# GpSimd's gathers as straight-line code that reads the resident index table, and an accumulator fill in 25 parts

**Profile.** The page is one execution under the profiler, slowest core; times in us unless marked ns, Lnnn a source line. Parts: engine busy times, 40 slices in busy tenths (PEclk is TensorE's granted clock), DMA queues, the critical chain, the costliest instruction groups (busy, mean ns, idle before and its releaser), DMA issues.

```text
span 4502.0 us, 87350 instructions
## 1 busy us (share of the span) xinstructions
PE 3265.8 (73%) x19078; PEld 2431.3 (54%) x19078; DVE 3551.3 (79%) x6622; ACT 3026.9 (67%) x6621; POOL 3247.0 (72%) x3376
## 2 busy tenths in 40 slices
PE   3777777777777777777757777777777677677775
PEld 2544444444444444444426666666666666666663
DVE  7888888998988898988876667667667676676676
ACT  5777777777777777777765555555556555555555
POOL 1777777777777777777617777777777777777775
PEclk9999999999999999999988888888888888888888
DMA  5777777777777777777653334344333334343335
GB/s 188 193 204 204 204 205 204 206 206 204 205 206 203 205 205 204 206 205 204 184 184 106 109 106 108 106 108 108 105 109 106 106 108 108 106 108 106 108 107 152
DMA packets 373305, 709.91 MB, mean 158 GB/s; under 512 B 83216, under 2 KB 83344, under 8 KB 372768
## 3 DMA queue, kind: packets, MB, share of 16 engines
q1 hardware_dynamic: 265104, 482.27, 35.5%
q0 software_dynamic: 107664, 223.20, 21.6%
HBM read 569.86 MB, written 135.27 MB: 157 GB/s over the span
## 4 chain that ended last, share of the span: by engine, by line
DMA 39%; issue 26%; POOL 16%; DVE 8%; PE 4%; ACT 3%; DVEq 2%; ACTq 1%; POOLq 0%; SPq 0%
DMA gathered<-h,idx 37%; POOL gathered L350 8%; POOL gathered L332 7%; DVE message L749 2%; PE bank L609 2%; DVE idx L747 2%; PE bank L508 1%; ACT message L486 1%; DVE logs L863 1%; ACT start_rows L484 1%; DVEq L713 1%; DVE idx L837 1%; DVE acc L850 1%; DVEq L747 1%; DMA edges<-x_cols 1%
## 5 line engine op out<-in xcount | busy, mean ns | idle before, releaser
L332 POOL DMA_INDIRECT gathered<-h,idx x1664 | 1624.1, 976 | 598.6 <-issue 397.2
L350 POOL DMA_INDIRECT gathered<-h,idx x1664 | 1570.4, 944 | 537.7 <-issue 443.2
L484 ACT ACTIVATE start_rows<-gathered,cut_start 128x128 f32<-128x128 f32 x1664 | 648.9, 390 | 769.8 <-DMA gathered<-h,idx 742.4
L508 PE MATMUL bank<-ident,message 128*128 128x128 f32 x3428 | 602.5, 305 | 322.7 <-DVE acc L759 261.7
L411 ACT ACTIVATE logs<-logs 128x1024 f32<-128x1024 f32 (+1 forms) x418 | 440.3, 1053 | 387.8 <-DVE logs L740 387.8
L508 PEld LDWEIGHTS bank<-ident,message 128*128 128x128 f32 x3428 | 445.7, 158 | 420.7 <-ACT message L416 355.0
L486 ACT ACTIVATE message<-gathered,cut_rest 128x128 f32<-128x128 f32 x1664 | 642.4, 386 | 0.0
L534 PE MATMUL bank<-basis,w 128*128 128x512 f32 x832 | 470.3, 647 | 234.2 <-ACT basis L440 231.2
L609 PE MATMUL bank<-hot,scan_rows 128*128 128x128 f32 x3328 | 560.6, 322 | 0.0
L603 PE MATMUL bank<-ones_bf 1*128 1x128 bf16 x416 | 95.3, 229 | 581.0 <-DVE acc L850 578.4
L740 DVE SCALAR_TENSOR_TENSOR logs<-logs,bank 128x1024 f32<-128x1024 f32 (+1 forms) x418 | 505.2, 1209 | 3.5 <-ACT logs L428 2.4
(11 more groups left out here) (110 smaller groups left out, 6205.0 us busy)
## 6 DMA issues: line engine op xcount, KB each, us to landing
spread<-in_dist_rows SPq DMA_DIRECT2D x416, 256.0 KB, 3.6
edges<-in_edge SPq DMA_DIRECT2D x416, 256.0 KB, 3.2
filtered_edges<-filtered SPq DMA_DIRECT2D x416, 256.0 KB
edges<-filtered_edges SPq DMA_DIRECT2D x416, 256.0 KB, 2.7
gathered<-h,idx POOLq DMA_INDIRECT x3328
h<-message SPq DMA_DIRECT2D x50, 256.0 KB, 2.1
gathered<-in_x_rows SPq DMA_DIRECT2D x25, 256.0 KB, 2.7
edges<-in_x_cols SPq DMA_DIRECT2D x25, 256.0 KB, 3.6
```

Source lines behind the costliest of these rows:

```text
L332: pool.indirect_dma_start(out=ga[u][:, t * P:(t + 1) * P], out_offset=None, in_=h0_dram, in_offset=bass.IndirectOffsetOnAxis(ap=idx[u][:, ...
L350: pool.indirect_dma_start(out=ga[u][:, t * P:(t + 1) * P], out_offset=None, in_=h1_dram, in_offset=bass.IndirectOffsetOnAxis(ap=idx[u][:, ...
L484: nc.scalar.activation(start_rows[k][:, t * P:(t + 1) * P], ga[u][:, t * P:(t + 1) * P], ACT.Copy, scale=cut_start[:, bass.ds(s * T + t, 1)])
L508: last = nc.tensor.transpose(out_bank[:, t * P:(t + 1) * P], tile_of(t), ident[:])
```

**Old kernel.**

- time, median of 3 runs: 4502.37 us (4499.15 to 4505.67)
- profiled execution: its own time: 4503.89 us
- its span: 4502.0 us, mean granted TensorE clock 0.913
- busy: PE 73%, DVE 79%, ACT 67%, POOL 72%
- chain that ended last: DMA 39% (gathers 37%), issue 26%, POOL 16%, DVE 8%, PE 4%
- gathers of layer 0: first one starts at 102.75 us
- gathers of layer 1: first one starts at 2350.80 us, last one at 4427.14 us
- accumulator fill: one memset of 128x12929, 10.87 us, from 2309.17 us

**Computes.**

```python
# layer 0
h = relu(layernorm(x))
msg = relu(h[src] + edge_attr)
x1 = x + mlp((1 + eps) * h + segment_sum(msg, dst))
# layer 1
h = relu(layernorm(x1))
bf = ssp(ssp(basis(edge_weight) @ W1 + b1) @ W2 + b2)   # ssp: softplus - log 2
msg = h[src] * edge_attr * bf * cutoff(edge_weight)
out = x1 + ssp(segment_prod(msg, dst) @ W3 + b3)
```

**Patch.** The gathers of both layers are written out, batch by batch, with constant waits, and read their indices in the table itself. VectorE's copies of indices, the four index tiles, their semaphores and a counting semaphore go. So a gather waits for the table, for the rows in DRAM and for its buffer. The table's load moves to the front of GpSimd's queue and gets a semaphore of its own. The fill of `acc` becomes 25 memsets, each after the matmul that read its group.

```diff
-        src_i = sb("src_i", [P, NC + 4 * T], I32)
-        idx = [sb(f"idx{i}", [P, T], I32) for i in range(4)]
+        src_i = sb("src_i", [P, NC], I32)
...
-            def gather_0(s, u):
-                wait(pool, idx0_set, s + 1)
-                wait(pool, added, s - 3)
-                pool.sem_inc(gathers_due, 1)
+            def gather(b, table, landed_in):
                 for t in range(T):
                     pool.indirect_dma_start(
-                        out=ga[u][:, t * P:(t + 1) * P], out_offset=None, in_=h0_dram,
-                        in_offset=bass.IndirectOffsetOnAxis(ap=idx[u][:, t:t + 1], axis=0)).then_inc(g0_in[u], 16)
+                        out=ga[b % 4][:, t * P:(t + 1) * P], out_offset=None, in_=table,
+                        in_offset=bass.IndirectOffsetOnAxis(ap=src_i[:, b * T + t:b * T + t + 1], axis=0)).then_inc(landed_in[b % 4], 16)
+            pool.dma_start(src_i[:], src_t).then_inc(src_in, 16)
             for tile, dram in consts:
                 pool.dma_start(tile, dram).then_inc(const_in, 16)
 
             pool.wait_ge(a_norm, NG)
             for k in range(2):
                 pool.wait_ge(h0_out[k], landed(NG, k, 2))
-            pipeline(pool, NB, 0, gather_0)
-            def gather_1(s, u):
-                wait(pool, idx1_set, s + 1)
-                wait(pool, masked, s - 3)
-                pool.sem_inc(gathers_due, 1)
-                for t in range(T):
-                    pool.indirect_dma_start(
...
-            pool.wait_ge(b_hid, NG)
-            nc.gpsimd.memset(acc[:], 1.0).then_inc(acc_ones, 1)
+            pool.wait_ge(src_in, 16)
+            for b in range(NB):
+                wait(pool, added, b - 3)
+                gather(b, h0_dram, g0_in)
+
+            for g in range(NG):
+                pool.wait_ge(b_hid, g + 1)
+                nc.gpsimd.memset(acc[:, g * B + 1:(g + 1) * B + 1], 1.0).then_inc(acc_ones, 1)
             for k in range(2):
                 pool.wait_ge(h1_out[k], landed(NG, k, 2))
-            pipeline(pool, NB, 0, gather_1)
+            for b in range(NB):
+                wait(pool, masked, b - 3)
+                gather(b, h1_dram, g1_in)
...
                     wait(dve, g0_in[u], fills(s, u, 4, 64))
-                    V.tensor_copy(idx[u][:], src_i[:, bass.ds(s * T + 4 * T, T)]).then_inc(idx0_set, 1)
                     wait(dve, e_in[u], fills(s, u, 4, 16))
...
             dve.wait_ge(codes_ready, 1)
-            for u in range(4):
-                V.tensor_copy(idx[u][:], src_i[:, u * T:(u + 1) * T]).then_inc(idx0_set, 1)
...
-                if live(s, 0, NB):
-                    wait(dve, g1_in[u], fills(s, u, 4, 64))
-                    V.tensor_copy(idx[u][:], src_i[:, bass.ds(s * T + 4 * T, T)]).then_inc(idx1_set, 1)
...
-            for u in range(4):
-                dve.wait_ge(g0_in[u], landed(NB, u, 4, 64))
-                V.tensor_copy(idx[u][:], src_i[:, u * T:(u + 1) * T]).then_inc(idx1_set, 1)
             dve.wait_ge(b_norm, NG)
             link(V.tensor_copy(node_row, iota[:]))
-            dve.wait_ge(acc_ones, 1)
+            dve.wait_ge(acc_ones, NG)
```

More of the change, by code:

```diff
@@ L163, in program @@
         const_in = sem("const_in")
+        src_in = sem("src_in")
         ends_set = sem("ends_set")
@@ L186, in program @@
         acc_ones = sem("acc_ones")
-        gathers_due, edge_loops = sem("gathers_due"), sem("edge_loops")
-        idx0_set, idx1_set, e_in = sem("idx0_set"), sem("idx1_set"), sems("e_in", 4)
+        edge_loops = sem("edge_loops")
+        e_in = sems("e_in", 4)
         dist_in, g0_in, filt_out = sems("dist_in", 4), sems("g0_in", 4), sems("filt_out", 2)
@@ L214, in program @@
             (dst_i[:], dst_t), (prev_i[:], prev_t), (next_i[:], next_t),
-            (base_i[:], base), (src_i[:], src_t),
+            (base_i[:], base),
         ]
@@ L342, in _ @@
                 pool.wait_ge(h0_out[k], landed(NG, k, 2))
-            pipeline(pool, NB, 0, gather_0)
-            def gather_1(s, u):
-                wait(pool, idx1_set, s + 1)
-                wait(pool, masked, s - 3)
-                pool.sem_inc(gathers_due, 1)
-                for t in range(T):
-                    pool.indirect_dma_start(
-                        out=ga[u][:, t * P:(t + 1) * P], out_offset=None, in_=h1_dram,
-                        in_offset=bass.IndirectOffsetOnAxis(ap=idx[u][:, t:t + 1], axis=0)).then_inc(g1_in[u], 16)
-            pool.wait_ge(b_hid, NG)
-            nc.gpsimd.memset(acc[:], 1.0).then_inc(acc_ones, 1)
+            pool.wait_ge(src_in, 16)
[5 more added lines that the diff above has]
+                nc.gpsimd.memset(acc[:, g * B + 1:(g + 1) * B + 1], 1.0).then_inc(acc_ones, 1)
             for k in range(2):
                 pool.wait_ge(h1_out[k], landed(NG, k, 2))
-            pipeline(pool, NB, 0, gather_1)
+            for b in range(NB):
+                wait(pool, masked, b - 3)
+                gather(b, h1_dram, g1_in)
             def add_x1(s, u):
@@ L927 @@
         "x_cols": xp.reshape(groups, B, P).transpose(0, 2, 1),
-        "src_t": np.pad(by_edge(srcp), ((0, 0), (0, 4 * T))),
+        "src_t": by_edge(srcp),
         "dst_t": by_edge(dstp), "prev_t": by_edge(before), "next_t": by_edge(after),
```

**Outcome.** Change in run time: -1.3%.

The changed kernel takes 4445.51 us (median of 4 runs, 4444.57 to 4446.83) where the kernel before took 4503.59 us beside it: a ratio of 0.9873, 95% interval 0.9855 to 0.9890, 58 us less. The forecast was 4482 us, 20.5 us less. The span of the profiled execution went from 4502.0 to 4444.1 us.

What follows compares the result with a forecast made beforehand. GpSimd's gathers were taken to bound both turns of edges. Gains of 11.5 us (layer 0's start), 4 (layer 1's start) and 5 (fill) made 20.5 us off 4502.4, so 4482 us, range 4458 to 4497.

Steps and rivals of the forecast that it cites:

- What bounds the kernel: Both turns of edges: GpSimd's gathers bound them, 0.944 us each with 0.30 us ahead, 4.99 us per batch of four.
- Straight-line code brings nothing: Gather loops of both layers: the first gathers, already straight-line, keep the same pace, so writing them out gains nothing.
- The index copies lie on VectorE, which waits for gathers, so nothing on the path goes with them: VectorE's index copies in the edges: removing them takes nothing off the path, a gain of zero.
- an excess of some 53 us: Layer 0's 1664 gathers, mean 976 ns: about 53 us more, put down to VectorE's adds and expected to stay.
- Without the copy the excess may double: Layer 0's edges: excess per gather doubles from 32 to 64 ns, 53 us more, about 4535 us; slower given 0.07.
- The starts: First gathers of each layer: 17.5 us earlier in layer 0, 16 us in layer 1; 11.5 and 4 us stay.
- the setup's price: Start of each layer's edges: VectorE's setup alternates with gathers and takes back some 6 us, then some 12 us.
- The fill: MLP's end: dividing it frees VectorE of 10.75 us, perhaps half given back in 25 small hold-ups, 5 us gained.

**Why the forecast had the direction right and the size wrong.**

The change took 58 us off 4503.6, a ratio of 0.9873 (0.9855 to 0.9890); the forecast was 4482 us, 20.5 us less, and its range ended at 4458. The main cause is that VectorE's index copies went: each had delayed the add behind it, so that more adds ran into the start of a gather and held it up. In layer 0 that was worth 32 us by the traces, 26.5 us came back with the copies put back alone, and the forecast had it at zero.

**What bounds the kernel: right.** GpSimd's gathers run one behind the other at 1.25 us in both turns of edges, before and after. After the change the chain that ended last is 71% GpSimd and 23% the gaps between its instructions.

**Straight-line code brings nothing: right.** With the two gather loops written out alone in the old kernel the ratio was 1.0004 (0.9994 to 1.0013).

**"The index copies lie on VectorE, which waits for gathers, so nothing on the path goes with them": wrong, and the main miss.** The forecast saw that layer 0's gathers had an excess of some 53 us (time beyond the 1.249 us from start to start of free gathers), put it down to VectorE's adds, which is right, and took it to stay, which is not. The copies set *when* the adds ran. With them an add started 0.226 us after its rows had landed: 0.148 us went by until the copy started, which had to work out its address from the loop's counter, and the add started 0.078 us later. Without them it was 0.024 us for 296 of 406 adds and 0.12 us for 101. The rows land 0.58 to 0.59 us after a gather's start in the median, and an add that started 0.745 to 1.21 us after that start ran well into the next gather: 270 of 271 such adds held it, until 0.82 us after the add's end, and of 122 that started before 0.74 us none did. So the median add moved from 0.81 to 0.63 us after a gather's start, from one side of that line to the other, and the held gathers of layer 0 fell from 278 of 1664 with 52.8 us to 111 with 20.7 us, besides four at the start that the setup held.

With the copies put back into the changed kernel, read by nothing and waited for by nothing, 277 gathers were held for 51.0 us, and the ratio to the kernel before rose from 0.9873 to 0.9932, 26.5 us. With a copy of the same size out of PSUM in that place, at a fixed address, adds started 0.10 us after the landing, 135 gathers were held for 24.9 us, and the ratio was 0.9881 (0.9864 to 0.9897). No run delayed the adds without a copy; that the delay counts, and not the memory that the copy reads, is read from the traces. Where a copy overlapped the end of a gather it was held, up to 0.42 us instead of 0.17, but the add started 0.078 us after the copy's start all the same: of 94 copies of over 0.25 us in the kernel before only 16 stood ahead of a held gather, of 213 copies of at most 0.18 us 161.

The Trainium skill's page "SBUF — State Buffer", section "SBUF: two separate sides", names a lock between VectorE and GpSimd that a VectorE instruction with two inputs in SBUF takes against a GpSimd instruction that reads SBUF: what starts first holds the shared port pair for its whole length, and the other "fully blocks". The traces agree for an add that is under way when a gather starts. They don't for an add that starts 0.1 to 0.7 us into a gather: it kept its 0.69 us and wasn't blocked. Here the measurement decides, and what the copies' removal gained rests on it.

**"Without the copy the excess may double" as the way to the slower side: wrong in sign.** That the add would meet the gathers otherwise is what happened, but the excess fell, by 32 us.

**The starts: right in kind, too small.** The first gather of layer 0 started 16.8 us earlier (forecast 17.5), that of layer 1 16.2 us nearer to the setup (forecast 16). The forecast let VectorE's setup, the instructions that it runs once ahead of a layer's edges, take back 6 and 12 us; it took 3.0 and 6.7. GpSimd lost a gather's hold-up and not the whole of each setup instruction: gathers took 1.46 to 2.46 us instead of 0.94 beside setup instructions of 1 to 1.9 us, which were not held themselves. That left 23 us where the forecast had 15.5, and the setup's price was the term sized too high. With the first copies moved early alone, the old kernel took 20 us less (0.9955, 0.9938 to 0.9972).

**The fill: right in kind, half the size.** One memset of 10.87 us had stopped VectorE for 10.75 us in the chain between the layers. In 25 parts of 0.53 us it costs little: the step from layer 0's last gather to the setup became 10.2 us shorter, and with the fill divided alone in the old kernel 9.2 us shorter; that kernel took 11 us less (0.9975, 0.9965 to 0.9984). The forecast gave back half.

So by the two traces 32 us are the copies (52.7 us of excess to 20.7), 23 the starts, setup's share taken off, and 10 the fill, 65 together; some 8 us go the other way and leave the 58, since a free gather took 1.251 to 1.252 us after and 1.249 before. That last is no price of the change: the changed kernel with the copies back has 1.2494 us in layer 0 with the same table and the same straight-line code, and the old kernel with its loops written out 1.2513. What sets it from one execution to the next stays open. So does what moves layer 0's excess between kernels that all have the copies: it was 41 to 53 us in five traces, against 24 and 25 in the two without copies out of the index table.

**What to carry to other kernels.**

A short instruction off the critical path can set the phase of a long one that holds the critical engine; before it is called free, measure how long after its release the instruction behind it starts, with and without it. Ends that coincide are not yet a cause: copies that ended with a gather delayed no add more than the others. And an instruction put in as a control must match in its address too: the copy with a fixed address started 0.11 us earlier than the one whose address the loop works out. Where one engine's durations are at times longer, compare the start and the end of the long ones with the other engine's instructions: here one distance of 0.82 us told the holder. Here a long fill by GpSimd was better cut and put behind the readers of each part, as it had stopped VectorE for its whole length.

**What the runs showed of the hardware that I had not expected.**

- An add with both inputs in SBUF that is under way when an indirect gather of GpSimd starts holds it: in the kernel before the gather ended 0.81 to 0.84 us after the add (272 held gathers between 150 and 2200 us). The same add that starts 0.1 to 0.74 us into a gather neither holds it nor is held (0.69 us, as ever).
- A 128x4 copy out of SBUF into SBUF that started in the last 0.19 to 0.43 us of a gather ended with it (185 of 185 in the kernel before, 0.18 to 0.42 us); one that started earlier in the gather took its usual 0.17 us and ended inside it (48 of 48). The copy out of PSUM took 0.15 to 0.17 us throughout.
- A VectorE copy whose address comes from a loop's counter started 0.148 us after the landing that it waited for, one with a fixed address 0.024 us after it.
- A GpSimd memset of 128x12929 stopped a 128x4 VectorE instruction for its whole length, 10.75 us instead of 0.15.
